# Five-stage transformer kernel: where the last store is awaited, who finishes the last rows, and when one weight is loaded

**Profile.** How to read it: one execution, slowest core, us unless ns; L and a number is a source line. 1 busy time by engine, 2 the same in 40 slices (tenths; PEclk the granted TensorE clock), 3 DMA queues, 4 the chain that set the end, 5 groups by cost and what they waited for, 6 DMA issues and landing times. The chain is left out here.

```text
span 2658.7 us, 45233 instructions
## 1 busy us (share of the span) xinstructions
PE 2419.5 (91%) x16852; PEld 1987.7 (75%) x16852; DVE 1802.4 (68%) x3052; ACT 1349.3 (51%) x2031; POOL 939.5 (35%) x1050
## 2 busy tenths in 40 slices
PE   7999868999999999999999969999778887999998
PEld 5777655777777777777777758888657776888887
DVE  6888865786768767776777636676476656666564
ACT  5666533666666666666666643333234433333322
POOL 1232423454436354545444322212256642001000
PEclk8999978999999999999999979999889997999999
DMA  4101113433343333333343234332210004231321
GB/s 139 30 32 51 30 55 109 128 96 104 98 130 103 103 91 122 119 103 100 106 135 106 72 100 130 98 106 67 79 66 35 26 37 127 47 75 32 84 55 42
DMA packets 193803, 223.80 MB, mean 84 GB/s; under 512 B 37401, under 2 KB 157233, under 8 KB 189937
## 3 DMA queue, kind: packets, MB, share of 16 engines
q1 hardware_dynamic: 191792, 220.38, 27.9%
q10 hardware_dynamic: 1792, 0.53, 0.1%
HBM read 150.95 MB, written 55.73 MB: 78 GB/s over the span
## 5 line engine op out<-in xcount | busy, mean ns | idle before, releaser
L1240 DVE TENSOR_REDUCE l_negmax<-l_mx 128x1 f32<-128x512 f32 (+3 forms) x608 | 394.3, 654 | 134.4 <-PE l_mx L1637 133.6
L1486 ACT ACTIVATE l_Phi<-l_s 128x1024 fp32r<-128x1024 f32 x288 | 295.1, 1025 | 184.7 <-PE l_s L1659 177.8
L1252 DVE TENSOR_TENSOR l_Plo<-l_s,l_Phi 128x1024 fp32r<-128x1024 f32 x288 | 350.1, 1216 | 16.6 <-ACT l_s L1490 16.0
L1670 PE MATMUL l_o<-l_Phi,l_V 128*128 128x256 f32 x1152 | 308.9, 290 | 7.2 <-ACT l_Osb L1498 2.5
L1657 PE MATMUL l_s<-l_QA,l_KK 128*128 128x512 f32 x576 | 280.4, 487 | 32.8 <-DVE l_Plo L1252 28.5
L1670 PE MATMUL l_o<-l_Plo,l_V 128*128 128x256 f32 x1152 | 301.8, 284 | 0.0
L1490 ACT ACTIVATE l_s<-l_s 128x1024 f32<-128x1024 f32 x288 | 295.0, 1024 | 0.0
L2785 ACT ACTIVATE m_hidhi<-m_h 128x512 fp32r<-128x512 f32 x168 | 106.2, 632 | 356.1 <-DVE m_h L2634 356.1
L1637 PE MATMUL l_mx<-l_KK,l_QA 128*128 128x512 f32 (+3 forms) x768 | 272.6, 395 | 13.3 <-DVE l_negmax L1240 10.7
L1670 PEld LDWEIGHTS l_o<-l_Phi,l_V 128*128 128x128 f32 x1152 | 220.9, 192 | 42.3 <-issue 30.8
L1670 PEld LDWEIGHTS l_o<-l_Plo,l_V 128*128 128x128 f32 x1152 | 220.6, 192 | 13.3
(11 more groups left out here) (471 smaller groups left out, 6400.1 us busy)
## 6 DMA issues: line engine op xcount, KB each, us to landing
l_qd<-l_qs SPq DMA_DIRECT2D x256, 128.0 KB, 2.4
l_QA<-l_qd SPq DMA_DIRECT2D x64, 512.0 KB, 3.5
l_QB<-l_qd SPq DMA_DIRECT2D x64, 256.0 KB, 4.2
l_R<-l_rd SPq DMA_DIRECT2D x128, 128.0 KB, 2.9
m_spread<-m_combs SPq DMA_DIRECT2D x62, 256.0 KB, 5.2
m_spread<-m_combs SPq DMA_DIRECT2D x124, 128.0 KB, 5.0
xs<-next_store SPq DMA_DIRECT2D x32, 256.0 KB, 2.0
l_rps<-l_rp SPq DMA_DIRECT2D x128, 64.0 KB, 1.9
```

Source lines behind the costliest of these rows:

```text
L1240: v.tensor_reduce(negmax[:, n % 2, at + h0:at + h1], piece_of(number, chunk), AX.X, ALU.max, negate=True).then_inc(reduced, 1)
L1252: v.tensor_tensor(Plo[:, s % 3].rearrange("p u h q -> p (u h q)"), S2[s % 2][:, :], Phi[:, s % 3].rearrange("p u h q -> p (u h q)").bitcas ...
L1486: a.activation(Phi[:, s % 3].rearrange("p u h q -> p (u h q)"), S2[s % 2][:, :], ACT.Exp, scale=L_D ** -0.5).then_inc(exped, 1)
L1670: mm = pe.matmul(O[:, odd * 2 * P:(odd + 1) * 2 * P].rearrange("p (j q) -> p j q", j=2), V[:, b % 2, k, 64 - 64 * odd:192 - 64 * odd], src ...
```

**Timings so far.**

- time, median of 3: 2664.89 us (2661.84 to 2667.55)
- the profiled execution: 2660.7 us, its span 2658.7 us
- PE busy: 2419.5 us, 91%
- DVE busy: 1802.4 us, 68%
- ACT busy: 1349.3 us, 51%
- POOL busy: 939.5 us, 35%
- all DMA: 223.80 MB, mean 84 GB/s

**Task.**

```python
# layer 0
h = _layernorm(x) * (1 + ca) + sa
x = x + ga * windowed_attention(h)                # 16 heads, window 64
h = _layernorm(x) * (1 + cb) + sb
x = x + gb * ffn0(h)                              # latent attention, then experts (8, top 2, and 1 shared)
# layer 1
h = _layernorm(x) * (1 + ca) + sa
x = x + ga * rope_attention(h)                    # one head of 256, causal; q and k are rotated
h = _layernorm(x) * (1 + cb) + sb
x = x + gb * ffn1(h)                              # experts (16, top 4, in groups) and a shared one
```

**Patch.** The last store of each of the first four stages now counts on a semaphore that outlives the stage, and the next stage waits for it before the first transfer that could collide with it. The block that cleared the semaphores after every stage is gone: SyncE of the next stage clears those of the stage before behind its first loads. In both expert stages DVE does the last two rows of the last chunk, which POOL did. `scale` and `bias` of `Ahead` become the halves of one buffer `pair`, and m0 loads the rope stage's key weights into it.

```diff
-@contextmanager
-def cleared_after(nc, used):
-    yield
+def clear_all(nc, used):
     with nc.Block() as block:
...
+        self.pair = sb("pair", [P, 2, C])
+        self.scale, self.bias = self.pair[:, 0, :], self.pair[:, 1, :]
...
+        self.stored, self.weight = signal("stored"), signal("weight")
+        self.finished = []
...
+    def clear_finished(self, sp, used):
+        for nums in ranges(self.finished):
+            sp.sem_clear(nums)
...
 # w (r has the same), in place of the wait for all stores
-                    .then_inc(xstore, 16)
+                    .then_inc(nxt.stored if (b, i) == (B - 1, 3) else xstore, 16)
...
-            sp.wait_ge(xstore, 64 * B)
+            sp.wait_ge(xstore, 64 * B - 16)
...
 # l, at its start and at its end
             sp.dma_start(wkva[:, :, :], W["l_wkva"]).then_inc(pload, 16)
+            sp.wait_ge(nxt.stored, 16)
             for dst, src in ((cos, K["l_cos"]), (sin, K["l_sin"])):
...
+            nxt.clear_finished(sp, sems.used)
             swap_query(0)
...
-                    sp.dma_start(Ud[:, b * TT:(b + 1) * TT, :], ub[:, b % 2]).then_inc(ustore, 16)
-            sp.wait_ge(ustore, B * 16)
+                    sp.dma_start(Ud[:, b * TT:(b + 1) * TT, :], ub[:, b % 2])\
+                        .then_inc(nxt.stored if b == B - 1 else ustore, 16)
+            sp.wait_ge(ustore, B * 16 - 16)
...
 # r, at its start
-        wq, wk, wv = (sb(n, [P, KC, C]) for n in ("wq", "wk", "wv"))
+        wk = nxt.pair
+        wq, wv = (sb(n, [P, KC, C]) for n in ("wq", "wv"))
...
-            sp.dma_start(wk[:, :, :], W["r_wk"]).then_inc(wload[0], 16)
             sp.dma_start(wq[:, :, :], W["r_wq"]).then_inc(wload[1], 16)
...
             load_gate(1)
+            nxt.clear_finished(sp, sems.used)
+            sp.wait_ge(nxt.stored, 48)
...
-                a.wait_ge(wload[n], 16)
+                a.wait_ge(wload[n] if n else nxt.weight, 16)
...
 # m0 and m1, SyncE
-                sp.dma_start(dst, xb[:, b % 2, rows, :]).then_inc(xstore, 16)
+                final = first and (b, c) == (B - 1, NH - 1)
+                sp.dma_start(dst, xb[:, b % 2, rows, :]).then_inc(nxt.stored if final else xstore, 16)
...
+            nxt.clear_finished(sp, sems.used)
+            sp.wait_ge(nxt.stored, 32 if first else 64)
             if first:
+                sp.dma_start(nxt.pair[:, :, :], W["r_wk"]).then_inc(nxt.weight, 16)
                 load_u(0)
...
-            sp.wait_ge(xstore, 32 * B)
+            sp.wait_ge(xstore, 32 * B - 16 * first)
...
 # m0 and m1, DVE, at the end of out_rows
+                if chunk == NH * B - 1:
+                    last = slice(2, 4)
+                    v.wait_ge(y, B * TT)
+                    if first:
+                        v.tensor_tensor(tmp[:, last, :], tmp[:, last, :],
+                                        gates[:, b % 2, None, :].broadcast_to([P, 2, C]), ALU.mult)\
+                            .then_inc(scaled_rows, 1)
+                        v.wait_ge(scaled_rows, 1)
+                    v.wait_ge(xload[b % 2], 32 * (b // 2 + 1))
+                    v.tensor_tensor(xb[:, b % 2, TT - 2:TT, :], xb[:, b % 2, TT - 2:TT, :], tmp[:, last, :], ALU.add)\
+                        .then_inc(added, 2)
...
 # m0 and m1, POOL
-                for t in range(4 * c, 4 * c + 4):
+                for t in range(4 * c, 4 * c + (2 if chunk == NH * B - 1 else 4)):
...
 # build
-                with Semaphores() as sems, cleared_after(nc, sems.used + carried.used if nxt.stage == 4 else sems.used):
+                with Semaphores() as sems:
                     phase(sems)
+                nxt.finished = sems.used
+            clear_all(nc, nxt.finished + carried.used)
```

More of the change, by code:

```diff
@@ L106, in __init__ @@
         self.rows, self.store = sb("rows", [P, TT, C]), sb("store", [P, 3, TT, C])
-        self.scale, self.bias = sb("scale", [P, C]), sb("bias", [P, C])
+        self.pair = sb("pair", [P, 2, C])
+        self.scale, self.bias = self.pair[:, 0, :], self.pair[:, 1, :]
         self.st, self.mv = sb("st", [P, TT, 6]), sb("mv", [P, TT, 2])
@@ L113, in __init__ @@
             signal(n) for n in ("rowed", "scaled", "shifted", "stat2", "root2"))
+        self.stored, self.weight = signal("stored"), signal("weight")
+        self.finished = []
     def local(self):
         return self.st, self.mv, self.std, self.rstd, self.minus_half
+    def clear_finished(self, sp, used):
+        assert not {x.num for x in used} & {x.num for x in self.finished}
+        for nums in ranges(self.finished):
+            sp.sem_clear(nums)
     def load(self, sp, src):
@@ L2344, in experts @@
         spread_ready = [signal(f"spread{i}") for i in range(SLOTS)]
-        shared_out = signal("shares")
+        shared_out, scaled_rows = signal("shares"), signal("scaled_rows")
         split_last = signal("split_last")
```

**After the run.** The edit hardly moved the run time (-0.39%).

| | before | after |
|---|---|---|
| time, median of 13 | 2663.71 us (2657.37 to 2668.99) | 2653.67 us (2648.67 to 2659.78) |
| ratio | | 0.9961, 95% interval 0.995 to 0.9973 |
| the profiled execution | 2660.7 us, span 2658.7 us | 2656.6 us, span 2654.8 us |
| PE busy | 2419.5 us | 2426.2 us |

The kernel is 10.0 us faster by the medians, 7.2 to 13.3 us by the interval. The two profiled executions differ by only 4.1 us, so one trace against the other can't be read from end to end; it has to be read joint by joint.

The account below looks back on a forecast made before the run. No engine was taken to bound the kernel at the joints, but the wait for the last store's landing and the engines' meeting. Terms of 2.0 + 3.3 + 2.7 + 2.0 + 2.5 + 0.8 = 13.3 us gave 2651.5 us, range 2645 to 2658.

Parts of the forecast that it names:

- the sum: Gains at the four joints, then in m0's and m1's last rows: 2.0 + 3.3 + 2.7 + 2.0 + 2.5 + 0.8 = 13.3 us.
- No engine bounds a joint, the landing of the store does: At each joint everything stands still until the last store lands (2.0 or 3.9 us) and the engines meet; that wait goes.
- An earlier start moves the whole stage forward, less a little for the shared DMA engines: Behind each joint, work needs only rows in SBUF, so the next stage moves forward; stores sharing DMA give a little back.
- the term of 3.3 us from l to m0: Joint from l to m0: 3.3 us saved by not awaiting the 1024 KB store, which lands in 3.9 us.
- DVE's two rows in m0 save 2.5 us, in m1 0.8 us: Last rows of m0: half of POOL's 6 us, less the engines' mutual cost, 2.5 us; in m1 0.8 us.
- Loading the key weights earlier is worth nothing: Rope stage: the earlier load gains nothing by itself, as ACT reaches the key weights only after its token copies.
- The way to the other side: Early loads queue behind stores, SyncE's clears delay later transfers by some microseconds per stage: about 2670 us; chance of slower 0.03.

**Why the prediction was right.**

The forecast was 2651.5 us within 2645 to 2658, 13.3 us of gain by the sum; measured were 2653.67 us and a gain of 10.0 us (7.2 to 13.3). The main cause is the one that it named: the engines no longer stand still at a joint until the last store has landed. With that wait put back at the end of each stage, and all else as changed, the kernel took 2661.98 us, ratio 0.9987 (0.9974 to 0.9999) to before, against 0.9961 (0.995 to 0.9973) with the change: about 7 of the 10 us. The other parts are small. With that wait put back, the gaps at the joints were still 0.35 to 0.39 us shorter than before, 1.5 us in all, which is what leaving out the block for the clears is worth. DVE's two rows alone gave a ratio of 0.999 (0.9979 to 1.0), about 2.7 us, the earlier weights alone 0.9997 (0.9984 to 1.0011), nothing that can be told.

- **No engine bounds a joint, the landing of the store does.** Right. At the joint from l to m0 SyncE waited 3.5 us for the store of `u` and 0.2 us for each of two meetings of the engines; after the change one meeting of 0.2 us is left. The gaps from the last row to the next stage's first matmul fell from 2.92, 4.75, 3.53 and 2.88 us to 0.90, 0.86, 0.85 and 0.84 us, 10.6 us in all, where the terms of the sum were 2.0, 3.3, 2.7 and 2.0 us. The Trainium skill, "DMA: Bandwidth & Descriptors", section "Anatomy of one DMA — SWDGE (gpsimd) path", puts about 2 us of fixed cost on a transfer that is issued from GpSimd, most of it the receipt of the write. These stores are issued from SyncE: 256 KB landed in 2.0 us and 1024 KB in 3.8 us (before) and 3.9 us (after). A line through 2.0 and 3.8 us leaves about 1.4 us for a store of no bytes, an estimate from these two rows, so the trace agrees that most of the 2.0 us is not transfer, with a smaller fixed part.

- **An earlier start moves the whole stage forward, less a little for the shared DMA engines.** Right in the main, but the reason given, that the work that follows needs only rows already in SBUF, holds for PE's first transposes alone: the copies behind them wait for a load that SyncE issues only once the stage has begun. So the term of 3.3 us from l to m0 was too large: 3.9 us came off at the first matmul and 2.2 us were left at the turn of the first `comb`, 26.59 against 24.36 us behind l's last row. The load that ACT waits for in m0, 1 KB of `m_w_ln`, is issued 0.8 us behind the store of 1024 KB. Ahead of the change it landed in 1.7 us, behind it in 3.3 us. ACT began its token copies 6.43 us behind l's last row before and 4.12 us after (4.10 to 4.13 us in all four kernels that don't await the store), so 1.6 of 3.9 us went back. From r to m1, behind a store of 256 KB, the same load landed in 1.7 us. The copies, before and after:

```profile
1568.91 0.69 ACT L2766 ACTIVATE m_hT<-m_z,m_w_ln 128x512 f32<-128x512 f32 x1 [11.28 <-DMA m_w_ln<-in_m_ln]
...
1573.68 0.69 ACT L2791 ACTIVATE m_hT<-m_z,m_w_ln 128x512 f32<-128x512 f32 x1 [8.96 <-DMA m_w_ln<-in_m_ln]
```

The DMA issues of the kernel after, from 1569 to 1575 us (KB each, us to landing):

```profile
u<-next_store SPq DMA_DIRECT2D x1, 1024.0 KB, 3.9
...
m_w_ln<-in_m_ln SPq DMA_DIRECT2D x1, 1.0 KB, 3.3
```

- **DVE's two rows in m0 save 2.5 us, in m1 0.8 us.** Right: the tails went from 6.47 to 4.29 us and from 3.30 to 2.49 us. Half of POOL's 6 us in m0 is 3.0 us and 2.2 us were saved, so the two engines cost each other 0.8 us where the prediction allowed 0.5 us. DVE's multiply and add of 128 x 512 took 1.12 and 1.04 us beside POOL, where a DVE operation of that shape alone takes 0.69 us, and POOL's took 1.17 and 1.05 us in place of 0.72. The Trainium skill, "SBUF — State Buffer", section "SBUF: two separate sides", has a DVE operation with two inputs in SBUF and a GpSimd operation take one shared pair of ports as an exclusive lock for a whole instruction, so that the later one waits. The rows agree: from 1913.57 us on the operations of the two engines end in turn, POOL, DVE, POOL, DVE, POOL, each 0.55 or 0.58 us behind the one before.

- **Loading the key weights earlier is worth nothing.** The reason given misses what waits, though the step moved the time by nothing that can be measured. It was argued that ACT comes to the key weights only after its token copies, which is so. But their 256 KB stood ahead of the value weights in the same queue, and for the value weights ACT and DVE do wait, DVE ahead of everything that it has to rotate. The split of the value weights on ACT, before and after:

```profile
1927.90 0.63 ACT L2086 ACTIVATE r_wvhi<-r_wv 128x512 fp32r<-128x512 f32 x1 [4.73 <-DMA r_wv<-in_r_wv]
...
1924.83 0.63 ACT L2096 ACTIVATE r_wvhi<-r_wv 128x512 fp32r<-128x512 f32 x1 [3.20 <-DMA r_wv<-in_r_wv]
```

In the kernels that don't await the store, with the load put back in the rope stage the split of the value weights began 9.98 and 10.37 us behind m0's last row, with it in m0 9.00 and 9.21 us: about 1 us. In the kernels that do, the split began at 13.20 and 12.43 us with the load in the rope stage and at 11.23 and 13.22 us with it in m0, which scatters too much to show it. As the only change to the kernel before the earlier load gave a ratio of 0.9997 (0.9984 to 1.0011).

- **The way to the other side: the early loads queue behind the stores and the clears delay transfers.** The first half is there from l to m0, for 1.6 us. The second is small where it can be seen: in m0, between two issues of SyncE where the clears now stand, 0.2 us more passed than before. The latent stage was 7.8 us longer in the trace after than in the trace before, which looked like a price of the change. It need not be one: in the kernel before with the key weights alone moved, whose latent stage is unchanged, it took 1174.01 us, against 1162.66 us in the trace of before and 1170.46 us in that of after. Three traces of kernels that clear as before have a mean of 1168.7 us, five of kernels that clear in the next stage 1170.9 us, so a price of a few us there is neither shown nor excluded.

What stays open: the sum of 13.3 us lies at the edge of the measured interval. Read at a landmark well behind each joint (the first attention scores of l, the turn of m0's first `comb`, ACT's first `r_khi`, the first `m_g` matmul of m1), the two traces give 0.5 us from w to l, 2.2 from l to m0, 2.2 in m0's tail, 4.2 from m0 to r, 1.5 from r to m1 and 0.8 in m1's tail, 11.4 us in all. So in this pair four terms of the sum were too large, by 1.5, 1.1, 0.3 and 0.5 us, and one was too small by 1.5 us, from m0 to r, where about 1 us is the key weights that were put at nothing: that the total came so close is in part luck. The 1.5 us missing from w to l were there in the three other kernels that don't await the store. What lies between 11.4 and 10.0 us is no larger than the interval leaves undecided, and no run was made to find it.

**What to carry to other kernels.**

Where stages of a kernel meet, look at what SyncE waits for at the end of each: a last store that nothing of the next stage reads for some time can be awaited there, on a semaphore that outlives the stage, and its landing comes off the wait ahead of the next stage's first matmul (1.6 to 3.5 us each here). The small loads that open the next stage may then be better ahead of that store or in the stage before, which was not tried here: 1 KB took 3.3 us behind a store of 1024 KB in place of 1.7 us. A gain of ten microseconds in a kernel whose middle stage scatters by eleven can't be read from the length of two traces. It takes repeated times, and landmarks on either side of each joint, one of them well behind the first matmul, from several traces.

**What the runs showed of the hardware.**

**The clock of PE over a short pause.** PE is idle between r and m1. From left to right a row gives the stretch, its length, busy time and count of PE, PEld, DVE, ACT and POOL, the granted clock, and DMA. First the kernel before, the stage's first 2.3 us and the pause ahead of it:

```profile
2194.30:2196.60 2.30, 2.29 (x11) 2.30 (x12) 0.00 (x0) 0.65 (x1) 0.00 (x0) 0.50 0.24 36
2189.30:2194.30 5.00, 0.02 (x1) 0.02 (x1) 0.00 (x0) 0.47 (x1) 1.45 (x2) 0.99 0.13 52
```

The kernel after, the same two:

```profile
2191.40:2193.70 2.30, 1.94 (x16) 1.73 (x16) 0.00 (x0) 0.52 (x1) 0.00 (x0) 1.00 0.66 148
2188.50:2191.40 2.90, 0.04 (x1) 0.00 (x0) 0.00 (x0) 0.47 (x1) 1.44 (x2) 1.00 0.00 0
```

In the 4 us ahead of the pause PE was busy for 3.78 us and the clock was 1.00 in both. Behind a pause of 4.99 us the granted clock was 0.50 (1.2 GHz) and the first four transposes took 1.08 us; behind one of 2.95 us it was 1.00 (2.4 GHz) and they took 0.63 us. The first four transposes took 0.63 us in all four kernels that don't await the store there, and 1.08 or 1.09 us in all four that do, with pauses of 4.64 to 5.00 us. The pause alone doesn't set the clock. Ahead of m0 PE stood idle for only 1.32 us, and the first four transposes took 1.09 us in the trace after: there PE had been busy for 2.93 of the 5.40 us before them and the granted clock was already 0.50. In the run with the key weights back in the rope stage, with the same pause and the same busy time ahead of it, the clock was 1.00 at these transposes and they took 0.63 us.

From r to m1 the full clock gave nothing back in time, as the next step, ACT's copies, waits for `m_w_ln`: SyncE issued that load with the first transposes, and ACT was idle for 4.13 us on it.

**The scatter of one stage.** The latent stage, full of short transfers that wait for each other, took 1162.66 to 1175.86 us in eight traces, and most of the spread between executions of this kernel can lie there. Without the latent stage the profiled executions of the kernel before and of the one with the key weights alone took 1498.0 and 1498.3 us, with it 2660.7 and 2672.3 us. The tails and the gaps to the first matmul repeat to within 0.05 us in kernels that treat them alike.
